# Scores of the first attention layer as three float32r products, and the head norm's sums taken by ScalarE

## What was changed

The copy of the turned q and k by ScalarE now writes the high part (float32r), and VectorE then subtracts it from the bank to give the low part; only this subtraction raises t_copied. A score is made of high k by high q, high k by low q and low k by high q, added up in PSUM. The squares of the head norm are taken by ScalarE in 16 instructions of 128 columns per unit, each of which also writes its sum, in steps 1 to 4, instead of one of 2048 columns at step 4; VectorE's reduction over them goes, and its cosine, sine and root work moves to steps 5, 6 and 7.

```diff
+            q_high, k_high = over("a0_q_high", "q_ch", 0, [P, B, T]), over("a0_k_high", "k_ch", 0, [P, B, T])
+            q_low, k_low = over("a0_q_low", "x_tok", 0, [P, B, T]), over("a0_k_low", "big_c", 4 * T, [P, B, T])
+            high_copied = Rises(sem("a0_high_copied"), UNITS * 4)
...
-                        ins = nc.tensor.matmul(dst[:, a:z], k_ch[:, b, k * P:(k + 1) * P], q_ch[:, b, a:z],
-                                               start=True, stop=not own)
+                        keys = slice(k * P, (k + 1) * P)
+                        nc.tensor.matmul(dst[:, a:z], k_high[:, b, keys], q_high[:, b, a:z], start=True, stop=False)
+                        nc.tensor.matmul(dst[:, a:z], k_high[:, b, keys], q_low[:, b, a:z], start=False, stop=False)
+                        ins = nc.tensor.matmul(dst[:, a:z], k_low[:, b, keys], q_high[:, b, a:z], start=False,
+                                               stop=not own)
...
-                def squares(t, u):
-                    act.wait_ge(p_copied.sem, p_copied.here(t, (u + 1) * TB))
-                    wait(act, summed, t, u)
-                    nc.scalar.activation(square, qk[:, u % 2], ACT.Square).then_inc(squared.sem, 1)
+                def squares(t, u, i):
+                    act.wait_ge(p_copied.sem, p_copied.here(t, u * TB + i + 1))
+                    if i == 0:
+                        wait(act, summed, t, u)
+                    for x in range(2):
+                        ins = nc.scalar.activation(square[:, i, x, :], qk[:, u % 2, i, x, :], ACT.Square,
+                                                   accum_out=mean_sq[:, 2 * i + x:2 * i + x + 1])
+                    if i == TB - 1:
+                        ins.then_inc(squared.sem, 1)
...
-                    dst = (q_ch, k_ch)[q // 2]
-                    nc.scalar.copy(dst[:, u % 2, (q % 2) * CH:(q % 2 + 1) * CH], m(q)).then_inc(t_copied.sem, 1)
+                    dst = (q_high, k_high)[q // 2]
+                    nc.scalar.copy(dst[:, u % 2, (q % 2) * CH:(q % 2 + 1) * CH], m(q)).then_inc(high_copied.sem, 1)
...
-                            if PROJECT * k == TB and not (last and u >= 2):
-                                squares(*later)
+                            if 1 <= k <= TB // PROJECT and not (last and u >= 2):
+                                for i in range(PROJECT * (k - 1), PROJECT * k):
+                                    squares(*later, i)
...
-                def sum_squares(t, u):
+                def take_low(t, u, q):
+                    dve.wait_ge(high_copied.sem, high_copied.here(t, u * 4 + q + 1))
+                    part = slice((q % 2) * CH, (q % 2 + 1) * CH)
+                    high, low = ((q_high, q_low), (k_high, k_low))[q // 2]
+                    split_low(low[:, u % 2, part], m(q), high[:, u % 2, part]).then_inc(t_copied.sem, 1)
+
+                def by_cos(t, u):
                     dve.wait_ge(squared.sem, squared.here(t, u + 1))
-                    nc.vector.tensor_reduce(mean_sq.rearrange("p (t k) -> p t k", k=2), square, AX.X, ALU.add
-                                            ).then_inc(summed.sem, 1)
-
-                def by_cos(t, u):
                     wait(dve, q_turned, t, (u - 1) * 4)
...
-                early = (sum_squares, by_cos, upper_by_sin, roots)
+                early = (by_cos, upper_by_sin, roots)
                 late = (lower_by_sin, rotate, norm_q)
...
+                            if k >= TURN_STEP and not (last and u == UNITS - 1):
+                                take_low(*following, k - TURN_STEP)
                             add_up(turn, u, k)
                             if k < len(late) and not (last and u == UNITS - 1):
                                 late[k](*following)
                             if k in OUT_STEPS and not (first and u == 0):
                                 norm_group(*earlier, OUT_STEPS.index(k))
-                            if k >= TURN_STEP and not (last and u >= 2):
-                                early[k - TURN_STEP](*later)
+                            if k > TURN_STEP and not (last and u >= 2):
+                                early[k - TURN_STEP - 1](*later)
```

More of the change, by code:

```diff
@@ L285, in inverse_root, with root_of @@
             dve_step.done(dve, nc.vector.tensor_scalar(v, src, scale, eps, ALU.mult, ALU.add))
+            root_of(dve, dst, v)
+        def root_of(dve, dst, v):
             dve_step.done(dve, nc.vector.tensor_scalar(dst.bitcast(I32), v.bitcast(I32), -0.5, float(0x5F3759DF),
@@ L803, in scalar @@
                         take(0, u, i)
-                    squares(0, u)
+                    for i in range(TB):
+                        squares(0, u, i)
                 for q in range(4):
@@ L821, in roots @@
                 def roots(t, u):
+                    nc.vector.tensor_scalar(root_v, mean_sq, 1.0 / D, RMS_EPS, ALU.mult, ALU.add).then_inc(summed.sem, 1)
                     dve.wait_ge(summed.sem, summed.here(t, u + 1))
-                    inverse_root(dve, rms.rearrange("p t k -> p (t k)"), mean_sq, root_v, 1.0 / D, RMS_EPS)
+                    root_of(dve, rms.rearrange("p t k -> p (t k)"), root_v)
                 def upper_by_sin(t, u):
@@ L890, in vector @@
                     part(0, 0)
+                for q in range(4):
+                    take_low(0, 0, q)
                 for part in early:
                     part(0, 1)
-                each_turn(dve, body, TURNS, UNITS * (ROOT_STEPS + 2))
+                each_turn(dve, body, TURNS, UNITS * (ROOT_STEPS + 1))
                 dve.wait_ge(out_done.sem, out_done.here(TURNS, 0))
```

## What the kernel has to compute

```python
def rmsnorm(x): return x / sqrt(mean(square(x), -1) + 1e-6)
q, k, v = x @ wq, x @ wk, x @ wv              # per head: (2, 8, 1024, 128)
q, k = rope(rmsnorm(q)), rope(rmsnorm(k))
p = softmax(where(causal, (q @ k.T) / 128, -inf))
y = sum over heads of (p @ v) @ wo
```

## Where the time went without the edit

| | |
|---|---|
| time, median of 3 runs | 2338.4 us (2333.57 to 2339.2) |
| profiled execution, its own time | 2334.54 us |
| its span in the trace | 2332.5 us |
| mean granted clock of TensorE | 0.908 |
| TensorE busy | 1924.8 us (83%) |
| TensorE weight loads | 1102.3 us (47%) |
| VectorE busy | 1393.6 us (60%) |
| ScalarE busy | 1226.4 us (53%) |

### One profiled run, no edit

The page is one execution under the profiler, slowest core; times in us unless marked ns, Lnnn a source line. Parts: engine busy times, 40 slices in busy tenths (PEclk is TensorE's granted clock), DMA queues, the critical chain, the costliest instruction groups (busy, mean ns, idle before and its releaser), DMA issues.

```text
span 2332.5 us, 31141 instructions
## 1 busy us (share of the span) xinstructions
PE 1924.8 (83%) x10159; PEld 1102.3 (47%) x10159; DVE 1393.6 (60%) x3033; ACT 1226.4 (53%) x1822; POOL 204.7 (9%) x209
## 2 busy tenths in 40 slices
PE   6999999937599999999369999739828999935893
PEld 2555555526355555555222222238724555424673
DVE  3777777651776777676584452153376665666565
ACT  3555555413465556655259999623335555533442
POOL 0000000023000000000000000044400000003532
PEclk9999999958699999999679999959959999966997
DMA  9300000021100000000100000032110000020311
GB/s 225 1 1 1 1 0 0 1 96 51 50 13 22 21 21 21 19 11 19 29 1 1 1 0 1 2 124 63 48 33 10 11 20 10 19 93 20 87 43 50
DMA packets 87179, 72.26 MB, mean 31 GB/s; under 512 B 29184, under 2 KB 76048, under 8 KB 86800
## 3 DMA queue, kind: packets, MB, share of 16 engines
q1 hardware_dynamic: 80912, 57.94, 10.2%
q0 software_dynamic: 6144, 12.76, 1.7%
HBM read 47.81 MB, written 22.67 MB: 30 GB/s over the span
## 4 chain that ended last, share of the span: by engine, by line
PE 61%; issue 13%; DVE 12%; POOL 6%; ACT 5%; DMA 2%; SPq 0%; DVEq 0%; ACTq 0%; POOLq 0%
PE ot L1142 10%; PE s L1125 6%; PE s L683 5%; PE ot L694 5%; PE s L1127 5%; PE ot L2929 5%; PE s L2954 4%; PE mm L651 4%; POOL f_rows L2107 3%; POOL sp_outs L2114 3%; PE mm L1165 2%; ACT probs L3007 2%; DVE stats L299 1%; PE mm L671 1%; PE mm L1112 1%
## 5 line engine op out<-in xcount | busy, mean ns | idle before, releaser
L1244 ACT ACTIVATE probs<-s,zeros 128x1024 f32<-128x1024 f32 (+4 forms) x384 | 343.9, 919 | 303.6 <-PE s L1127 191.2
L1321 DVE TENSOR_TENSOR big_c<-big_c,probs 128x1024 f32<-128x1024 f32 (+4 forms) x288 | 249.9, 896 | 82.2 <-ACT probs L1244 80.5
L1142 PE MATMUL ot<-probs,big_c 128*64 128x512 f32 (+3 forms) x1280 | 296.5, 575 | 0.0
L3007 ACT ACTIVATE probs<-s,zeros 128x1024 f32<-128x1024 f32 x256 | 267.3, 1113 | 34.3 <-PE s L2954 32.6
L1125 PE MATMUL s<-a1d_q_rows,a1d_k_high 128*128 128x512 f32 (+3 forms) x384 | 157.6, 411 | 7.2 <-DVE a1d_x_lo L933 7.2
L683 PE MATMUL s<-q_ch,k_ch 128*128 128x512 f32 (+3 forms) x384 | 153.7, 500 | 0.0
L788 ACT ACTIVATE probs<-s,zeros,half 128x1024 f32<-128x1024 f32 (+7 forms) x128 | 106.7, 834 | 87.4 <-PE s L683 78.3
L2954 PE MATMUL s<-q_ch,k_ch 64*128 64x512 bf16 x512 | 142.5, 386 | 9.1 <-ACT probs L3007 7.3
L694 PE MATMUL ot<-probs 128*128 128x512 f32 (+3 forms) x384 | 148.5, 496 | 0.1
L1127 PE MATMUL s<-a1d_q_rows,a1d_k_low 128*128 128x512 f32 (+3 forms) x384 | 142.6, 371 | 0.0
L2929 PE MATMUL ot<-probs,wide_w 128*32 128x512 f32 x1024 | 137.2, 609 | 1.1 <-ACT probs L3007 0.4
(11 more groups left out here) (366 smaller groups left out, 3585.3 us busy)
## 6 DMA issues: line engine op xcount, KB each, us to landing
out_w<-rec_dram SPq DMA_DIRECT2D x48, 256.0 KB, 3.9
f_w_raw<-in_f_w SPq DMA_DIRECT2D x16, 512.0 KB, 6.5
f_rows<-zero_row SPq DMA_DIRECT2D x4, 1518.0 KB, 15.8
f_rows_in<-f_rows SPq DMA_DIRECT2D x12, 396.0 KB, 5.8
f_raw<-in_f_w SPq DMA_DIRECT2D x8, 514.0 KB, 7.6
f_rows_in<-f_rows SPq DMA_DIRECT2D x8, 330.0 KB, 5.9
nrm<-sp_outs SPq DMA_DIRECT2D x4, 512.0 KB, 4.8
nrm_ch<-sp_outs SPq DMA_DIRECT2D x4, 512.0 KB, 4.7
```

The source lines that it names most:

```text
L1142: ins = nc.tensor.matmul(ot[h * DK:(h + 1) * DK, a:z], v[:, b, k, 0 if shared else h, :], probs[:, (2 * k + h) % RING, a:z], start=(k == 0 ...
L1244: nc.scalar.activation(probs[:, i % RING, low:T], s[h][:, low:T], ACT.Exp, bias=zeros[:], scale=scale).then_inc(exp_done.sem, 1)
L1321: nc.vector.tensor_tensor(part, part, probs[:, i % RING, low_of(k):T], ALU.add).then_inc(summed.sem, 1)
L3007: nc.scalar.activation(probs[:, (k % 2) * G2 + h, :], s[i % 2][:], ACT.Exp, bias=zeros[:], scale=D2 ** -0.5).then_inc(exp_done.sem, 1)
```

## A guess before measuring

It took TensorE as the first attention layer's limit (busy 99.2 of 100 us). 3.2 us in 15 units, 48, plus some 5 before the first unit gave 2391 us, range 2360 to 2412; slower 0.90.

## On the chip

The kernel now needs 1.7% more time.

The changed kernel takes 2376.95 us (2375.43 to 2377.06) against 2336.61 us for the kernel before: a ratio of 1.0172, 95% interval 1.0154 to 1.0189, so it is slower by 1.7%, about 40 us. The profiled execution's span is 2374.9 us.

The account below looks back on a forecast made before the run.

Parts of the forecast that it names:

- That TensorE would stand still, at the first projection, for VectorE: First projection of a unit: TensorE waits some 3.3 us per unit for VectorE's fourth subtraction, behind a 6.3 us chain.
- That the three products cost TensorE 0.7 us per unit: Scores on TensorE: wide chunks gain 0.16 us, narrower lose; 0.7 lost per unit, but counted steps 0 to 4 gain 0.1.
- That the start of the layer would cost 5 us: Before the first unit: some 5 us more, as ScalarE squares in 32 pieces instead of 2.
- That the squares are off the path in the units: ScalarE's squares within units: the sum lists no cost for them there, only some 5 us before the first unit.
- That the reduction lay ahead of the stretch, and dropping it helps little: VectorE's dropped reduction: it lay ahead of the stretch from the second bank's copy, so dropping it helps little; no size given.
- That 15 units pay the wait: First attention layer, 16 units: 3.2 us lost in each of 15 units, 48 us.

## Looking back

### Why the prediction was right, and which of its terms were not

The main cause of the slower time is that a transposed bank of q or k is now released by VectorE, which must subtract from it, and that the fourth subtraction stands in VectorE's program order behind the multiplications by cosine and sine; TensorE stands still at the first projection of a unit, 2.7 us each time in thirteen units and 1.5 in the first (37.2 us in 14 waits). With the cosine, sine and root work moved behind the fourth subtraction, and nothing else altered, the kernel took 2338.9 us instead of 2377.0; the kernel before took 2335.1 beside it. The forecast of 2391 us had this cause and the way right; it put the loss at 53 us where 40 were measured, as several terms of its sum were wrong.

- **That TensorE would stand still, at the first projection, for VectorE: right.** The chain of two additions, cosine, sine and three subtractions takes 6.06 us in the trace (203.33 to 209.39), where 6.3 was summed from single durations; neighbours on VectorE overlap by some 0.08 us each. TensorE came to the projection 3.4 us after the copy of the second bank and not 3.0, as that copy came sooner behind the shorter pieces of step 4: 0.93 us after the transposes of its bank began, and not 1.54. So the wait is 2.7 us and not 3.3.
- **That the three products cost TensorE 0.7 us per unit, of which the sum took 0.1 as a gain and the rest as hidden in the wait: wrong, they gain about 1.1.** The price of 0.23 us for any width came from rows with 512 columns. A product of 256 columns passes in 0.12 us and one of 128 in 0.11, and the first of the three begins 0.09 us sooner behind float32 work. With one float32 product in their place, and the subtractions kept, the kernel took 2400.4 us, 23 more; a unit took 1.6 us more, of which 1.1 are the products and 0.5 more falls of the clock. The Trainium skill (FP8 and Floating Point Precision, TensorE Precision Notes) tells that a true float32 product is four passes through the array; the trace agrees in that a float32 score of 512 columns holds TensorE for 0.86 us and a float32r product of that width for 0.23, about a quarter, and the change makes three of the four. By the page the gain would be a quarter of 0.86, an estimate of 0.21 us per wide chunk; the trace shows 0.14.
- **Left out of the prediction: the clock.** After eight of the thirteen long waits the granted clock falls to 0.50 (1.2 GHz) for some of the first products of the unit; such a unit takes 30.0 us and one without the fall 28.4, so that the mean loss is 1.07 us. It follows the waits, not the kind of product: it stayed with the single float32 product (clock 0.93 in 100 us of the layer) and went with the waits when the order was changed (1.00). The Trainium skill (TensorE: Matmul & The Clock Gate, A second HAM failure mode) tells of another kernel in which TensorE idles briefly between its groups of products and goes back and forth between the two clocks. The trace agrees. Why five of the waits were not followed by a fall, no run here shows.
- **That the start of the layer would cost 5 us: right for the 32 pieces, too little for the whole.** The first unit begins 7.0 us later, and its first two projections run at half pace (before, then after):

```profile
56.09 0.88 PE L651 MATMUL mm<-wide_w,x_ch 128*128 128x384 f32 x2 [0.77 <-ACT k_ch L768]
```

```profile
63.08 1.62 PE L658 MATMUL mm<-wide_w,x_ch 128*128 128x384 f32 x2 [1.49 <-DVE a_k_low L957]
```

  With the pieces alone, and neither the subtractions nor the three products, the unit began 5.3 us later than before (61.42); with the subtractions and products alone it began 1.35 later (57.44). The half pace is a further cost that was left out: with the pieces alone the first unit took 27.26 us instead of 24.24. Each piece is an instruction of 0.31 us and a read of its sum of 0.20, overlapped so that a piece takes 0.29; 16 are 4.7 us against 1.9. The Trainium skill (ScalarE: Activation LUTs, What ACT_TABLE_LOAD costs) gives 186 ns and 0.833 per element for an instruction with immediate scale and bias, 293 ns for 128 columns as an estimate, and the trace is near it with 310.
- **That the squares are off the path in the units: right.** With the pieces alone a unit took 26.77 us against 26.74.
- **That the reduction lay ahead of the stretch, and dropping it helps little: wrong.** In the trace of before it ran until 213.01, 1.85 us past the copy at 211.16 from which the chain was reckoned:

```profile
210.72 2.29 DVE L814 TENSOR_REDUCE var_eps<-big_b 128x16 f32<-128x2048 f32 x1 [1.11 <-ACT big_b L763]
```

  With the squares and the reduction left as before, so that the reduction stands between the first and second subtractions, the kernel took 2419.6 us, 43 more, and the waits of a unit were 4.9 us and not 2.7.
- **That 15 units pay the wait: wrong, thirteen do.** In the last two units VectorE has no cosine and sine work and TensorE no projection; the last three units together have one wait of 0.6 us for a subtraction, and take 2.5 us less than before.

The sum of a unit closes: 26.74 us before (the forecast called it about 25.6, but did not use this), 2.75 of wait, less 1.1 for the scores, gives 28.4, which the units at full clock take; with 1.07 for the clock in the mean it is 29.4. Twelve units make 32 us, the first unit 3.9, the start 7.0, and the last three units give back 2.5: 40.4 us of the 40.6 at the layer's end. The predicted 53 us was too much chiefly by the count: the last two units were reckoned at 3.2 us each, 6.4, where the last three gave back 2.5, a difference of 9. In the twelve units in between 3.2 us were reckoned and 2.7 measured, 6 us in all: the wait was taken 0.6 us too long and the products 1.0 too dear, and the clock, left out, gave 1.07 of that back. Against this stand 2 us too little for the start and 0.7 for the first unit. The errors thus partly cancelled, by luck, and the total was nearer than the terms.

### What to carry to other kernels

When an operation is moved from one engine to another, read what the second engine has in program order between this operation and the next one of its kind: a buffer's release that was prompt on an idle engine becomes as late as the longest work in front of it. Releases that the limiting engine waits for go first in the order, and work that is needed only later goes behind them; here that alone was worth 38 us. Even then the split saved no time: the three products gain 1.1 us per unit, but some 0.65 us of wait stayed in each and the first unit began 7 us later, and the kernel took 1.0014 times the time of before. A gain in products has to be set against the waits that its extra steps bring.

### What the hardware showed that was not expected

- Gaps of 2.7 us in a TensorE otherwise nearly always busy brought the granted clock to 0.50 after eight of thirteen of them, and cost 1.6 us each time beside the gap itself; with gaps of 0.65 us it stayed at 1.00 from 100 to 400 us.
- Three float32r products of 256 columns took 0.44 us together at full clock, as much as the single float32 product (0.43); three of 128 took 0.37 against 0.22; only from 384 columns on (0.62 and 0.65) are the three quicker by themselves.
